# Low one-hot rows as a product of two smaller one-hots, and seven step rows on ScalarE instead of ten

**Trace summary.** One profiled execution on the slowest core, in us unless ns is written; L12 is line 12 of the kernel. 1 busy time (PEld: TensorE's weight loads), 2 busy tenths in 40 slices (PEclk: granted clock), 3 DMA queues, 4 the chain that ended last, 5 costly groups with the idle time before them and its releaser, 6 DMA issues.

```text
span 735.0 us, 25011 instructions
## 1 busy us (share of the span) xinstructions
PE 644.2 (88%) x9162; PEld 603.3 (82%) x9162; DVE 584.1 (79%) x1823; ACT 531.0 (72%) x947; POOL 458.2 (62%) x433
## 2 busy tenths in 40 slices
PE   3687777777865859999999999999999999999996
PEld 3676666667521639999999999999999999999996
DVE  4699999899778986777777777777777777777774
ACT  3787777777672937777777777777777777777773
POOL 6977666666302045767767767767767767767753
PEclk9899999999995559999999999999999999999999
DMA  4245545546606901111111111111111111112210
GB/s 149 87 130 147 155 131 149 151 128 176 211 0 9 8 18 36 49 48 46 47 48 46 48 47 45 45 44 49 47 44 48 48 44 48 48 47 47 39 18 2
DMA packets 55297, 50.13 MB, mean 68 GB/s; under 512 B 23824, under 2 KB 40358, under 8 KB 55190
## 3 DMA queue, kind: packets, MB, share of 16 engines
q1 hardware_dynamic: 44626, 29.63, 17.3%
q0 software_dynamic: 9920, 18.90, 10.6%
q10 hardware_dynamic: 644, 0.12, 0.1%
HBM read 31.57 MB, written 18.81 MB: 69 GB/s over the span
## 4 chain that ended last, share of the span: by engine, by line
PE 68%; DVE 3%; ACT 2%; issue 1%; DMA 1%; POOL 0%; POOLq 0%; DVEq 0%
PE banks L833 58%; PE banks L802 3%; PE banks L840 2%; PE banks L756 1%; PE banks L750 1%; PE banks L767 1%; DVE r_slot L1065 1%; DMA tile_row<-token_rows,list_i 1%; PE banks L712 0%; ACT graph_before L636 0%; ACT iota_q L634 0%; ACT hi_step L652 0%; PE banks L751 0%; ACT hid_h L675 0%; DVE onehot L1041 0%
## 5 line engine op out<-in xcount | busy, mean ns | idle before, releaser
L1180 DVE TENSOR_TENSOR hid_l<-banks,hid_h 128x1024 f16<-128x1024 f32 x155 | 189.8, 1225 | 93.9 <-ACT banks L677 93.9
L833 PE MATMUL banks<-xh,wts 128*128 128x128 f16 x2480 | 235.2, 220 | 2.2 <-DVE xl L1146 2.2
L675 ACT ACTIVATE hid_h<-banks 128x1024 f16<-128x1024 f32 x155 | 158.7, 1024 | 104.4 <-PE banks L833 104.4
L833 PE MATMUL banks<-wts,hid_h 128*128 x2480 | 233.0, 219 | 0.0
L833 PE MATMUL banks<-wts,hid_l 128*128 x1240 | 223.7, 219 | 0.0
L530 POOL DMA_INDIRECT out<-result,list_i x155 | 157.4, 1015 | 100.1 <-DVE result L1157 99.8
L833 PE MATMUL banks<-xl,wts 128*128 128x128 f16 x1240 | 217.7, 220 | 0.0
L522 POOL DMA_INDIRECT tile_row<-token_rows,list_i x155 | 160.5, 1036 | 83.9 <-issue 83.9
L833 PEld LDWEIGHTS banks<-xh,wts 128*128 x2480 | 198.5, 98 | 2.7 <-DVE xl L1146 2.7
L833 PEld LDWEIGHTS banks<-wts,hid_h 128*128 128x128 f16 x2480 | 190.6, 98 | 1.8
L677 ACT ACTIVATE banks<-banks 128x1024 f32<-128x1024 f32 x155 | 156.2, 1008 | 4.9
(11 more groups left out here) (199 smaller groups left out, 915.2 us busy)
## 6 DMA issues: line engine op xcount, KB each, us to landing
x_in<-in_x SPq DMA_DIRECT2D x32, 256.0 KB, 3.0
adj_in<-in_adj SPq DMA_DIRECT2D x32, 256.0 KB, 3.4
token_rows<-x SPq DMA_DIRECT2D x32, 256.0 KB, 3.2
tile_row<-token_rows,list_i POOLq DMA_INDIRECT x155, 2.7
out<-result,list_i POOLq DMA_INDIRECT x155, 2.3
w_f<-in_w SPq DMA_DIRECT2D x2, 1024.0 KB, 6.5
token_rows<-scales SPq DMA_DIRECT2D x1, 256.0 KB, 21.6
gnn_w_in<-in_gnn_w ACTq DMA_DIRECT2D x1, 64.0 KB, 3.1
```

The lines of the kernel that those rows point to most:

```text
L675: act.activation(hid_h[:, u % 3], z, ACT.Gelu, scale=1.0 / WSCALE).then_inc(hh_ok, 1)
L833: last = pe.matmul(out, stationary, moving, start=start, stop=stop)
L1180: dve.tensor_tensor(hid_l[:, u % 3], z_u, hid_h[:, u % 3], ALU.subtract).then_inc(hl_ok, 1)
```

**Old kernel.**

| item | value |
|---|---|
| median of 3 runs | 737.58 us (737.19 to 738.8) |
| profiled execution | 736.74 us |
| its span | 735.0 us |
| PE / DVE / ACT / POOL busy | 88% / 79% / 72% / 62% of the span |
| chain that ended last, expert matmuls L833 | 58% of the span |
| chain, round matmuls L802 | 3% of the span |
| round matmuls, first start to end of the last | 239.26 to 263.45 us |
| granted TensorE clock, 239 to 245 us | 0.50 (1.2 GHz) |
| granted TensorE clock, 281 to 285 us | 1.00 (2.4 GHz) |
| DVE copy of sums L1094, each | 0.31 us |

**Task.**

```python
x = x + relu(norm_adj @ (layernorm(x) @ W.T + b))
logits = layernorm(x) @ Wr + br
top_p, top_idx = top_k(softmax(logits), 2)
weights = top_p / top_p.sum(-1)
h = gelu(einsum('end,edh->enh', xn * ln_g + ln_b, W1) + b1)
y = einsum('enh,ehd->end', h, W2) + b2
x = x + sum over the two chosen experts of weights * y
```

**Modification.** iota_lo is dropped. Each slot's low part is split into a number below eight and one below sixteen. Two one-hots over all 128 graphs are made once, ahead of the rounds: eights, multiplied by the token number, and sixteens. Each round makes lo_hot as one product of the two. ACT_HI falls from 10 to 7, so that DVE_HI rises from 6 to 9.

```diff
-ACT_HI = 10
+ACT_HI = 7
-            act.activation(iota_lo[:, :, :], low_no[:, :].unsqueeze(2).to_broadcast([P, P, WB]), ACT.Copy).then_inc(wide_ok, 1)
-            then(dve.tensor_scalar(part_i[:, :], slot_i[:, :], P - 1, None, ALU.bitwise_and))
-            dve.tensor_copy(lo_h[:, :], part_i[:, :]).then_inc(acc_used, 1)
+            dve.tensor_scalar(part_i[:, :], slot_i[:, :], 15, None, ALU.bitwise_and)
+            dve.tensor_scalar(eight_i[:, :], slot_i[:, :], 4, 7, ALU.logical_shift_right, ALU.bitwise_and)
             then(dve.tensor_scalar(slot_i[:, :], slot_i[:, :], P.bit_length() - 1, None, ALU.logical_shift_right))
             dve.tensor_copy(s["hi"], slot_i[:, :]).then_inc(acc_used, 1)
+            dve.tensor_copy(eight_h[:, :], eight_i[:, :])
+            dve.tensor_copy(sixteen_h[:, :], part_i[:, :]).then_inc(acc_used, 1)
             dve.wait_ge(acc_used, 2)
             dve.tensor_copy(hi_h[:, :], s["hi"]).then_inc(hot_eq, 1)
             dve.tensor_scalar(s["step_bias"], s["hi"], -1.0, 0.5, ALU.mult, ALU.add).then_inc(slot_ok, 1)
+            then(dve.tensor_tensor(eights[:, :, :], low_no[:, 0:8].unsqueeze(2).to_broadcast([P, 8, B]),
+                                   eight_h[:, :].unsqueeze(1).to_broadcast([P, 8, B]), ALU.is_equal))
+            dve.tensor_tensor(sixteens[:, :, :], low_no[:, 0:16].unsqueeze(2).to_broadcast([P, 16, B]),
+                              sixteen_h[:, :].unsqueeze(1).to_broadcast([P, 16, B]), ALU.is_equal)
+            then(dve.tensor_tensor(eights[:, :, :].rearrange("p a (n w) -> p a n w", w=WB),
+                                   eights[:, :, :].rearrange("p a (n w) -> p a n w", w=WB),
+                                   number[:, :].unsqueeze(1).unsqueeze(1).to_broadcast([P, 8, ROUNDS, WB]), ALU.mult))
             def hot(n):
                 cols = slice(WB * n, WB * (n + 1))
                 ge(dve, acc_ps, WB * (n - 1))
-                dve.wait_ge(hot_eq, n + 1)
-                dve.tensor_tensor(lo_hot[:, n % 2], iota_lo[:, :, :],
-                                  lo_h[:, cols].unsqueeze(1).to_broadcast([P, P, WB]), ALU.is_equal).then_inc(hot_eq, 1)
+                dve.wait_ge(hot_eq, 1)
+                dve.tensor_tensor(lo_hot[:, n % 2].rearrange("p (a b) w -> p a b w", b=16),
+                                  eights[:, :, cols].unsqueeze(2).to_broadcast([P, 8, 16, WB]),
+                                  sixteens[:, :, cols].unsqueeze(1).to_broadcast([P, 8, 16, WB]), ALU.mult)
                 dve.tensor_tensor(hi_ge[:, n % 2], iota_ge[:, :, :],
                                   hi_h[:, WB * n + ACT_HI:WB * (n + 1)].unsqueeze(1).to_broadcast([P, LISTS + 1, DVE_HI]),
-                                  ALU.is_ge)
-                dve.wait_ge(hot_eq, n + 2)
-                dve.tensor_tensor(lo_hot[:, n % 2], lo_hot[:, n % 2],
-                                  number[:, :].unsqueeze(1).to_broadcast([P, P, WB]), ALU.mult).then_inc(hot_ok, 1)
+                                  ALU.is_ge).then_inc(hot_ok, 1)
```

More of the change, by code:

```diff
@@ L166, in gnn_moe @@
         iota_e = sb("iota_e", [P, B, E], BF16)
-        iota_lo = sb("iota_lo", [P, P, WB], F16)
         iota_ge = sb("iota_ge", [P, LISTS + 1, DVE_HI], F16)
@@ L251, in gnn_moe @@
         tiles_end = sb("tiles_end", [P, PAIRS])
-        lo_h = sb("lo_h", [P, B], F16)
+        eight_i = sb("eight_i", [P, B], I32)
+        eight_h = sb("eight_h", [P, B], F16)
+        sixteen_h = sb("sixteen_h", [P, B], F16)
+        eights = sb("eights", [P, 8, B], F16)
+        sixteens = sb("sixteens", [P, 16, B], F16)
         hi_h = sb("hi_h", [P, B], F16)
@@ L1094, in keep_sums @@
                 dve.tensor_copy(sums[:, n, :], bank[3 + n % 2][:, 0:LISTS + 1]).then_inc(acc_used, 1)
-            dve.wait_ge(wide_ok, 4)
+            dve.wait_ge(wide_ok, 3)
             hot(0)
```

**Predicted.** The prediction took TensorE to replace VectorE as the pace of the rounds. Serial work ahead of them, +1.8 us, and 0 (-1.3 to +1.7) us for the rounds gave 739.4 us, range 737.5 to 741.0.

**Effect.** Run time went up by 1.3%.

| | before | after |
|---|---|---|
| median | 737.92 us (4 runs, 737.19 to 738.8) | 747.43 us (4 runs, 746.59 to 747.53) |
| ratio, 95% interval | | 1.0126 [1.0108, 1.0143] |
| profiled execution's own time | 736.74 us | 747.42 us |
| its span | 735.0 us | 744.1 us |
| rounds, first matmul to end of the last | 24.19 us | 28.07 us |

The account below looks back on a forecast made before the run.

Parts of the forecast that it names:

- VectorE and ScalarE fall below TensorE: In the eight rounds: VectorE falls from about 3.06 to 2.3 us a round, ScalarE from ten steps to seven; TensorE becomes the pace.
- The rounds stay at about 3.0 us each: In the eight rounds: TensorE needs 2.83 to 3.25 us a round, taken as 3.0 against 3.03 us before; almost no gain.
- the term of the sum for the rounds: All eight rounds together: a change of 0 us, between -1.3 and +1.7 us.
- New serial work of about 2.5 us ahead of the rounds, 1.8 us in sum: Before the first round: VectorE's 0.7 + 1.13 + 0.7 us, casts 0.15 to 0.3, first hot 0.9 shorter; adds 1.8 us.
- The sum: Whole kernel: +1.8 us ahead of the rounds and 0 (-1.3 to +1.7) us for the rounds, giving 739.4 us.
- The strongest way to the other side: Rounds: TensorE gets 2.4 GHz from the third, VectorE's 2.3 us sets pace, about 735.2 us; faster by over 0.2%: chance 0.07.

**Why the prediction was wrong.**

The direction was right, and the size missed by a factor of five. The main cause of the measured loss is the move of three step rows per round from ScalarE to hi_ge: it made TensorE the pace of the rounds, at 3.48 us a round, where VectorE had set it at 3.06 us. With the product kept and ten rows put back on ScalarE the rounds took 21.1 us instead of 28.07 us and the kernel 737.53 us, as before (ratio 1.0001); with seven rows alone and no product it took 743.3 us against 737.36 us.

**VectorE and ScalarE fall below TensorE.** Right. After the change VectorE waits 10.1 us for TensorE over the eight rounds, and the 128 matmuls stand in the chain as one piece.

**The rounds stay at about 3.0 us each.** This step failed. It priced an hi_ge matmul between 0.214 us, as read at a distance of six elements, and 0.26 us, worked out from long matmuls that read 256 bytes apart, and took that for an upper bound. Measured were 0.288 us at nine elements, and the term of the sum for the rounds, 0 (-1.3 to +1.7) us, came out at +3.88 us. Distance was known to matter, and its worst case was taken from another access pattern. With ten rows on ScalarE and hi_ge spread to a distance of nine, the six matmuls took 0.29 us each and the kernel 4.1 us more (741.65 us) than at a distance of six. With hi_ge contiguous, nine took 1.38 us in all instead of 2.77 us. Nine at 0.288 and seven at 0.127 us make 3.48 us; eight rounds make 27.8 us of the 28.07 us.

The sizes fit a price for each new 16-byte block of memory: 156 elements at a distance of 12 bytes open 117 blocks (156 x 12 / 16), at 18 or 20 bytes 156 blocks. Then 0.214 / 117 = 1.83 ns and 0.288 / 156 = 1.85 ns, and at 20 bytes (2.75 - 0.47) / 8 = 0.285 us gives 1.83 ns. This is a fit to three distances, not a shown mechanism; the reads 256 bytes apart, with 0.75 / 448 = 1.67 ns, lie under it, and contiguous reads (20 blocks, 0.127 us) are outside it. The Trainium skill, page SBUF — State Buffer, section "Door 1: The DMA port swizzle", says that the memory has 16-byte lines and that each access which crosses to a new line pays a penalty. The three distances agree with it.

**New serial work of about 2.5 us ahead of the rounds, 1.8 us in sum.** Right in kind, too small: measured were 3.46 us in sum, and 4.10 us for eights, sixteens and the product with number (238.14 to 242.24 us in the chain). The estimate by elements (0.7 and 1.13 us for eights and sixteens) was taken from operations none of whose operands is repeated along the innermost dimension. Here low_no is, and the two took 1.22 and 2.29 us, twice as long. With ScalarE writing those numbers out ahead they took 0.68 and 1.22 us, and the stretch up to the first matmul went from 7.99 to 6.40 us. The Trainium skill, page VectorE: DVE Perf Modes, section "What auto-detection actually checks", says that an operation with two sources makes two results a cycle if every tensor is 16-bit with a step of plus or minus one. A repeated innermost element has step zero; the four durations agree with the rule.

**The sum.** It left out what lies ahead of the change. In the profiled execution 1.73 us were lost there, in a second one of the same kernel 1.03 us. A later landing of the expert weights goes with it: ScalarE waited 3.1 us for them (w_f) in the changed kernel and 0.9 us in the kernel before. The kernel before has longer executions of its own: of 20, nine had a span of 736.4 us or more, the others 735.0 to 735.7 us. The changed kernel showed no execution free of the loss in 8. Every profile with seven rows (five) had 0.9 us or more of it and a wait of 2.5 to 3.1 us for the weights, every profile with ten rows (three) 0.25 us or less and a wait of 0.9 to 2.0 us. Three of the five, the first of the changed kernel among them, had a stretch at 1.2 GHz between 190 and 200 us (mean granted clock 0.83) and lost 1.6 to 1.7 us; the other two stayed at 1.00 there and lost 0.9 to 1.0 us. Whether the moved buffers, the weights' load or chance bring it was not tried and stays open.

Two numbers in the working don't follow from their terms, and neither changes the outcome. Two operations of 1.13 us, 0.55 and 0.31 us make 3.12 us and not 3.06; the round was 3.06 us because the next operation starts 0.23 us after the copy of the sums, which takes 0.31 us. A round of 2.83 us in place of 3.03 us saves 1.6 us in eight rounds, not the 1.3 us of the range.

**The strongest way to the other side.** The rival was that the rounds bring TensorE the 2.4 GHz clock. It did not come: all rounds ran at 0.50, though the matmuls followed each other without a pause. In the kernel with the product and ten rows it came for one stretch, from 247 to about 257 us, and hi_ge matmuls gained nothing from it (below).

What became of the gain of the product: with ten rows on ScalarE it took 3.1 us out of the rounds (24.19 to 21.1 us) and put 3.1 us ahead of them (4.53 to 7.66 us). The two cancel because ScalarE's 80 steps take 25.4 us without a pause, from 236.3 us on before and 236.5 us with the product, and the rounds end 1.6 to 1.7 us after the last of them, at 263.45 and 263.54 us. In the kernel before, a faster VectorE alone could have brought the end forward by about 0.15 us (an estimate: last step 261.71 us, one matmul of 0.13 us and six in 1.46 us make 263.30 us). So the product could pay only with fewer steps on ScalarE, and moving three of ten to hi_ge cost TensorE more than that gives; even with hi_ge contiguous the kernel took 740.64 us.

**What to carry to other kernels.**

Before shifting work between engines, price what the consumer pays to read the new layout: here a buffer that interleaves nine rows instead of six made each TensorE read a third dearer, and six rows padded to the distance of nine cost the same 0.29 us each, so it was the distance and not the number of rows. Before making the engine that sets the pace faster, look at the one just behind it: ScalarE, with 3.18 us of steps a round (25.4 / 8) and a head start, set the same end. Work moved out of a loop onto a serial stretch costs its full length; compare it with what the loop's pace gains, not with what the loop's operations lose. An operand repeated along the innermost dimension halved VectorE's speed for 16-bit data; where another engine is idle ahead, let it write the operand out.

**What the runs showed of the hardware.**

- At a distance of 12 bytes a TensorE matmul takes the same time at both clock levels. In the kernel with the product and ten rows the six on hi_ge took 1.47 us at 1.2 GHz (from 243.73 us) and 1.43 us at 2.4 GHz (from 248.29 us), while the ten contiguous ones before them started within 1.29 us (243.73 - 242.44) and 0.71 us (248.29 - 247.58). The granted clock of that kernel around them (window and its length; busy us and count of PE, PEld, DVE, ACT, POOL; granted clock; DMA share, GB/s):

```profile
242.00:244.00 2.00, 1.55 (x12) 1.54 (x13) 2.00 (x3) 2.00 (x7) 0.00 (x0) 0.50 2.02 11
244.00:247.00 3.00, 3.00 (x20) 2.48 (x19) 1.80 (x4) 3.00 (x11) 0.00 (x0) 0.51 1.84 12
247.00:249.00 2.00, 2.00 (x18) 1.61 (x17) 1.45 (x3) 2.00 (x8) 0.00 (x0) 1.00 1.33 10
```

- Writing at a distance costs VectorE too: hi_ge of 936 elements took 0.64 us when packed and 0.88 us when six of every nine elements were written.
- An inner length of nine cost VectorE's two-operand operation little: 1404 elements took 0.97 us, where a line through 0.68 us for 1024 and 1.22 us for 2048 elements gives 0.88 us (an estimate).
